# Last pass of a four-layer graph network: forward scan kept in PSUM, products on two engines, wider identity products

**Profile.** How to read it: one execution, slowest core, us unless ns; L and a number is a source line. 1 busy time by engine, 2 the same in 40 slices (tenths; PEclk the granted TensorE clock), 3 DMA queues, 4 the chain that set the end, 5 groups by cost and what they waited for, 6 DMA issues and landing times. The chain is left out here.

```text
span 6485.2 us, 99828 instructions
## 1 busy us (share of the span) xinstructions
PE 4192.4 (65%) x22438; PEld 3557.3 (55%) x22439; DVE 3893.3 (60%) x8429; ACT 2928.3 (45%) x7500; POOL 3943.2 (61%) x3835
## 2 busy tenths in 40 slices
PE   2344445444266656665657777777768888888883
PEld 1244444444155545554535555555558888888883
DVE  5355555555533333333546656566658999999998
ACT  1133333333211111111435555455538888888884
POOL 0566666664466556556256656566517888888884
PEclk9677667677577777777768778878889999999997
DMA  3444444443222222222011111111115555444442
GB/s 98 128 126 123 128 121 128 121 127 95 55 63 63 61 60 63 62 63 62 26 51 43 43 43 44 43 43 44 42 62 148 153 150 152 153 150 154 151 151 66
DMA packets 388980, 593.07 MB, mean 91 GB/s; under 512 B 114780, under 2 KB 217458, under 8 KB 388628
## 3 DMA queue, kind: packets, MB, share of 16 engines
q0 software_dynamic: 141696, 349.47, 19.6%
q1 hardware_dynamic: 242136, 238.10, 13.0%
q10 hardware_dynamic: 5052, 4.43, 0.3%
HBM read 561.50 MB, written 28.47 MB: 91 GB/s over the span
## 5 line engine op out<-in xcount | busy, mean ns | idle before, releaser
L927 DVE TENSOR_TENSOR acc<-acc,banks 128x256 f32 (+1 forms) x3520 | 1357.6, 386 | 2059.0 <-remote 915.5
L903 PE MATMUL banks<-e_rows,e_sel 128*128 128x256 f32 x3520 | 1016.3, 439 | 190.5 <-POOL e_rows L1441 176.1
L842 POOL DMA_INDIRECT e_rows<-up_t,e_index x800 | 786.1, 983 | 511.6 <-DVE e_msg L1247 283.2
L842 POOL DMA_INDIRECT e_rows<-x_t,e_index x800 | 768.1, 960 | 517.3 <-issue 225.2
L842 POOL DMA_INDIRECT e_rows<-kv_t,e_index x800 | 782.2, 978 | 486.4 <-DVE e_msg L1038 264.0
L842 POOL DMA_INDIRECT e_rows<-fsv_t,e_index x800 | 914.3, 1143 | 214.6 <-issue 154.9
L903 PEld LDWEIGHTS banks<-e_rows,e_sel 128*128 128x128 f32 x3520 | 741.5, 222 | 353.1 <-POOL e_rows L1441 226.7
L903 PE MATMUL banks<-e_msg,e_sel 128*128 128x137 f32 (+1 forms) x3520 | 880.3, 407 | 31.4 <-issue 23.2
L1004 PE MATMUL banks<-acc,e_sel_t 128*128 x1760 | 372.4, 379 | 761.6 <-DVE e_sel_t L971 542.4
L878 ACT ACTIVATE e_away<-node_iota,local 128x128 f32<-128x128 f32 x2640 | 845.4, 391 | 12.9 <-issue 6.6
L1095 ACT ACTIVATE e_rows<-banks,e_rows 128x128 f32<-128x128 f32 x880 | 249.3, 375 | 1181.6 <-remote 687.3
(11 more groups left out here) (197 smaller groups left out, 7532.3 us busy)
## 6 DMA issues: line engine op xcount, KB each, us to landing
e_near<-near_d SPq DMA_DIRECT2D x440, 258.0 KB
e_resets<-reset_d SPq DMA_DIRECT2D x220, 256.0 KB
e_attr<-in_attr_rows SPq DMA_DIRECT2D x880, 32.0 KB
e_rows<-kv_t,e_index POOLq DMA_INDIRECT x800
e_rows<-x_t,e_index POOLq DMA_INDIRECT x800
e_rows<-up_t,e_index POOLq DMA_INDIRECT x800
e_rows<-fsv_t,e_index POOLq DMA_INDIRECT x800
kv_t<-proj_kv SPq DMA_DIRECT2D x12, 512.0 KB, 5.0
```

What stands on the lines that cost most here:

```text
L842: G.indirect_dma_start(out=self.rows[:, u, i, 0:self.width], out_offset=None, in_=self.table, in_offset=bass.IndirectOffsetOnAxis(ap=index ...
L903: m = PE.matmul(bank[n_bank][:, col + at:col + at + rows.shape[1]], self.place_of_sel(g)[:, i, :], rows, start=True, stop=True)
L927: V.tensor_tensor(to, to, bank[n_bank][:, col:col + self.sums].unsqueeze(1), ALU.add).then_inc(self.s_added[i], 1)
```

**Starting point.**

| | before |
|---|---|
| median of 3 executions | 6485.64 us (6476.25 to 6494.73) |
| profiled execution, its own time | 6486.97 us |
| profiled execution, span | 6485.2 us |
| granted TensorE clock, mean over the span | 0.804 |
| busy: PE, DVE, ACT, POOL | 4192.4, 3893.3, 2928.3, 3943.2 us |
| first and last start of the backward scan | 4874.7 and 6386.8 us |

**Task.**

```python
f_src = (feat @ W_src.T + b_src).reshape(n, HEADS, OUT_FEATS)
f_dst = (feat @ W_dst.T + b_dst).reshape(n, HEADS, OUT_FEATS)
f_v = (feat @ W_v.T + b_v).reshape(n, HEADS, OUT_FEATS)
a = f_src[src] + f_dst[dst]
e = jnp.where(a >= 0, a, NEG_SLOPE * a)
seg_max = jax.ops.segment_max(e, dst, num_segments=n)
ex = jnp.exp(e - seg_max[dst])
seg_sum = jax.ops.segment_sum(ex, dst, num_segments=n)
rst = jax.ops.segment_sum(f_v[src] * (ex / seg_sum[dst]), dst, num_segments=n)
```

**Patch.** The forward scan writes its result back into the PSUM bank that it reads, and the backward scan reads that bank and writes the SBUF tile. The bank of the turned scores is doubled for this, and the bank of the differences halved. POOL multiplies the values of items 0 and 1 only and DVE those of items 2 and 3, with a semaphore for each, and the sums are split to match. The four identity products of 128 columns in two places become one of 512 columns. The exponential moves to lag 4, the shrink factor to lag 5, and the stages of an engine are reordered.

```diff
--- before.py
+++ after.py
@@ -893,9 +893,9 @@
                 return i, 0
             return GROUP // self.per_bank * g.at(self.turns) + i // self.per_bank, i % self.per_bank * self.sums
 
-        def scatter(self, g, parts):
-
-            for i in range(GROUP):
+        def scatter(self, g, parts, items=range(GROUP)):
+
+            for i in items:
                 n_bank, col = self.place(g, i)
                 if i % self.per_bank == 0 and g.old(self.turns):
                     PE.wait_ge(self.s_added[i + self.per_bank - 1], g.upto(-self.turns))
@@ -1276,11 +1276,11 @@
             minus, minus_node = ps.sb("minus", [P, P]), ps.sb("minus_node", [P, 1])
             apart = ps.sb("apart", [P, GROUP, P])
             s_resets = [ps.sem(f"resets{u}") for u in range(2)]
-            s_a, s_taken, s_l, s_turned, s_run, s_top, s_d, s_exp, s_msg = (
-                ps.sem(n) for n in ("a", "taken", "l", "turned", "run", "top", "d", "exp", "msg"))
+            s_a, s_taken, s_l, s_turned, s_run, s_top, s_d, s_exp, s_msg_g, s_msg_v = (
+                ps.sem(n) for n in ("a", "taken", "l", "turned", "run", "top", "d", "exp", "msg_g", "msg_v"))
             s_apart, s_gap, s_rise, s_shrink, s_first, s_f, s_others, s_scaled, start = (
                 ps.sem(n) for n in ("apart", "gap", "rise", "shrink", "first", "f", "others", "scaled", "start"))
-            B_A, B_L, B_D, B_F = (2, 3), 4, (5, 6), 7
+            B_A, B_L, B_D, B_F = (2, 3), (4, 5), 6, 7
             by_node = ByNode(ps, s_a, 2)
             distance, at_zero = ps.selector()
             V.memset(top[:, SPAN - 1, :], LOW).then_inc(start, 1)
@@ -1340,11 +1340,9 @@
                 if g.old(2):
                     PE.wait_ge(s_l, g.upto(-2))
                 for i in range(GROUP):
-                    to = bank[B_A[g.r2]][:, i * P:(i + 1) * P]
-                    PE.matmul(to, ident[:], ps.row(g)[:, i, 0:D], start=True, stop=False)
-                    m = PE.matmul(to, by_node.sel_t[:, g.r2, i, :], side(ds(tiles[i], 1)).rearrange("p a d -> p (a d)"),
-                                  start=False, stop=True)
-                m.then_inc(s_a, 1)
+                    PE.matmul(bank[B_A[g.r2]][:, i * P:(i + 1) * P], by_node.sel_t[:, g.r2, i, :],
+                              side(ds(tiles[i], 1)).rearrange("p a d -> p (a d)"), start=(i == 0), stop=False)
+                PE.matmul(quad(B_A[g.r2]), ident[:], ps.row(g)[:, :, 0:D], start=False, stop=True).then_inc(s_a, 1)
 
             def take(g):
                 A.wait_ge(s_a, g.upto(0))
@@ -1358,10 +1356,10 @@
 
             def by_channel(g):
                 PE.wait_ge(s_l, g.upto(0))
-                if g.old(1):
-                    PE.wait_ge(s_run, g.upto(-1))
+                if g.old(2):
+                    PE.wait_ge(s_top, g.upto(-2))
                 for i in range(GROUP):
-                    m = PE.transpose(bank[B_L][:, i * P:(i + 1) * P], ps.row(g)[:, i, 0:D], ident[:])
+                    m = PE.transpose(bank[B_L[g.r2]][:, i * P:(i + 1) * P], ps.row(g)[:, i, 0:D], ident[:])
                 m.then_inc(s_turned, 1)
 
             def top_before(g):
@@ -1372,16 +1370,16 @@
                 V.wait_ge(s_resets[g.r2], (g.turn(2) + 1) * 16)
                 if g.old(1):
                     V.wait_ge(s_top, g.upto(-1))
+                V.tensor_tensor_scan(bank[B_L[g.r2]], resets[:, g.r2, 0:EDGES], bank[B_L[g.r2]],
+                                     top_before(g), ALU.add, ALU.max).then_inc(s_run, 1)
+
+            def backward(g):
+                V.wait_ge(s_run, g.upto(0))
                 if g.old(SPAN):
                     V.wait_ge(s_d, g.upto(-SPAN))
                     V.wait_ge(s_rise, g.upto(1 - SPAN))
-                V.tensor_tensor_scan(top[:, g.at(SPAN)], resets[:, g.r2, 0:EDGES], bank[B_L],
-                                     top_before(g), ALU.add, ALU.max).then_inc(s_run, 1)
-
-            def backward(g):
-                V.wait_ge(s_run, g.upto(0))
                 V.tensor_tensor_scan(top[:, g.at(SPAN), ::-1], resets[:, g.r2, EDGES:0:-1],
-                                     top[:, g.at(SPAN), ::-1], LOW, ALU.add, ALU.max).then_inc(s_top, 1)
+                                     bank[B_L[g.r2]][:, ::-1], LOW, ALU.add, ALU.max).then_inc(s_top, 1)
 
             def shrinks(g):
 
@@ -1423,34 +1421,39 @@
 
             def below_top(g):
                 PE.wait_ge(s_top, g.upto(0))
-                if g.old(2):
-                    PE.wait_ge(s_exp, g.upto(-2))
+                if g.old(1):
+                    PE.wait_ge(s_exp, g.upto(-1))
                 for i in range(GROUP):
-                    to, of = bank[B_D[g.r2]][:, i * P:(i + 1) * P], slice(i * P, (i + 1) * P)
-                    PE.matmul(to, ident[:], ps.row(g)[:, i, 0:D], start=True, stop=False)
-                    m = PE.matmul(to, top[:, g.at(SPAN), of], minus[:], start=False, stop=True)
-                m.then_inc(s_d, 1)
+                    PE.matmul(bank[B_D][:, i * P:(i + 1) * P], top[:, g.at(SPAN), i * P:(i + 1) * P], minus[:],
+                              start=(i == 0), stop=False)
+                PE.matmul(quad(B_D), ident[:], ps.row(g)[:, :, 0:D], start=False, stop=True).then_inc(s_d, 1)
 
             def exps(g):
                 A.wait_ge(s_d, g.upto(0))
-                A.activation(ps.row(g)[:, :, 0:D], quad(B_D[g.r2]), ACT.Exp).then_inc(s_exp, 1)
-
-            def message(g):
-                G.wait_ge(s_exp, g.upto(0))
-                values = ps.row(g)[:, :, D:2 * D]
-                G.tensor_tensor(values, values, ps.row(g)[:, :, 0:D], ALU.mult).then_inc(s_msg, 1)
-
-            def sums(g):
-                PE.wait_ge(s_msg, g.upto(0))
+                A.activation(ps.row(g)[:, :, 0:D], quad(B_D), ACT.Exp).then_inc(s_exp, 1)
+
+            def message(engine, s_msg, items):
+                def stage(g):
+                    engine.wait_ge(s_exp, g.upto(0))
+                    values = ps.row(g)[:, items, D:2 * D]
+                    engine.tensor_tensor(values, values, ps.row(g)[:, items, 0:D], ALU.mult).then_inc(s_msg, 1)
+                return stage
+
+            def sums_a(g):
+                PE.wait_ge(s_msg_g, g.upto(0))
                 PE.wait_ge(ps.s_sel, g.upto(0))
-                ps.scatter(g, lambda i: [(0, ps.row(g)[:, i, :])])
-
-            ps.run([(0, gather), (2, load_resets), (5, message),
-                    (4, below_top), (1, both_ends), (5, factors), (2, by_channel), (5, sums),
-                    (5, distance), (5, at_zero), (2, take), (1, from_first), (5, exps), (4, shrinks), (5, at_firsts),
-                    (0, turn), (0, not_first),
-                    (6, scaled), (2, leaky), (3, forward), (6, ps.add(0, s_scaled)), (6, ps.add(1)), (6, ps.add(2)),
-                    (6, ps.add(3)), (3, backward)])
+                ps.scatter(g, lambda i: [(0, ps.row(g)[:, i, :])], (0, 1))
+
+            def sums_b(g):
+                PE.wait_ge(s_msg_v, g.upto(0))
+                ps.scatter(g, lambda i: [(0, ps.row(g)[:, i, :])], (2, 3))
+
+            ps.run([(0, gather), (2, load_resets), (5, message(G, s_msg_g, slice(0, 2))),
+                    (4, below_top), (1, both_ends), (2, by_channel), (5, factors), (5, sums_a), (5, sums_b),
+                    (5, distance), (2, take), (5, shrinks), (0, turn), (0, not_first), (1, from_first), (5, at_firsts),
+                    (5, at_zero), (4, exps),
+                    (2, leaky), (6, scaled), (6, ps.add(0, s_scaled)), (6, ps.add(1)), (6, ps.add(2)),
+                    (5, message(V, s_msg_v, slice(2, 4))), (6, ps.add(3)), (3, forward), (3, backward)])
 
     with root:
         setup()
```

**Outcome.** The kernel now needs 0.69% more time.

| | before | after |
|---|---|---|
| median | 6490.6 us (6476.25 to 6495.38) | 6529.89 us (6518.20 to 6560.13) |
| ratio to before, 95% interval | | 1.0069 [1.0052, 1.0087] |
| profiled execution, its own time | 6486.97 us | 6537.87 us |
| mean granted TensorE clock | 0.804 | 0.795 |

A forecast was written before the change was run, and what follows sets the result against it. DVE bounds the last pass: 6.94 - 1.53 + 0.47 = 5.88 us a step, then TensorE at 6.11 us; taken as 6.1 us, saving 0.84 x 220 = 185 us. Forecast 6300 us, range 6265 to 6375 us.

The forecast's parts named there:

- DVE bounds the pass, and the backward scan read from PSUM loses about 1.53 us, the price of POOL's multiply.: Last pass: DVE busy for 93% of a stretch, 6.94 us a step; moving the backward scan's read to PSUM saves 1.53 us.
- The rival in which the scan would stay at 2.79 us: Backward scan not faster, its resets still from SBUF, new multiply on top: 7.4 us a step, near 6590 us; slower 0.03.
- A DVE multiply of 256 columns adds at most 0.47 us, and may collide with POOL's half.: DVE's new half of the products: at most about 0.47 us a step; both operands in SBUF, so it may collide.
- Halving POOL's product only gives POOL room; with every engine close to its limit the step is 6.1 us.: POOL's 5.85 us a step less 0.64 us gives 5.2 us and issue gaps; step taken as 6.1 us, range 5.95 to 6.4.
- TensorE takes over as the bound.: After DVE's saving, TensorE bounds the last pass: busy 440.22 of 500 us, 6.11 us of a step at full clock.
- The new lags may add a short wait.: Reordered stages of the last pass: a possible short wait, given no size of its own, within steps of 5.95 to 6.4 us.
- The wider identity products are worth nothing.: TensorE's 512-column identity products stream as many columns as the narrow ones, so they were given no saving.

**Why the prediction was wrong.**

**The main cause** of the 0.7% is the split of the products over POOL and DVE. With all four items' products put back on POOL, and the rest of the change kept, the kernel took 6338.89 us against 6529.89 us: the split costs 191 us, more than the rest of the change gains. With narrow identity products in both kernels it costs 148 us (6572.14 against 6424.08).

- *DVE bounds the pass, and the backward scan read from PSUM loses about 1.53 us, the price of POOL's multiply.* Right for the scan. It measured 1.22 us after the change, against 2.79 us before, and DVE's busy time fell from 464 to 376 of 500 us. That DVE was the only bound was too simple: with the scan, the new lags and the new order alone the kernel took 6424.08 us, 68 us or some 0.3 us a step less. POOL was close behind: before the change its gathers, its products and the gaps in which it waits for nothing that the profile shows filled 956 of 1,000 us. The rival in which the scan would stay at 2.79 us, because its resets still come from SBUF, did not happen. The Trainium skill, page "SBUF — State Buffer", section "SBUF: two separate sides", says that DVE and GpSimd share a port pair as an exclusive lock, which a DVE operation with two SBUF inputs takes against a GpSimd operation that reads SBUF; the two lengths of this scan agree that the two engines hold each other up. The same passage says that whichever starts first keeps the ports and the other blocks; in this trace the scan started first in all 172 steps before the change, and it was the scan that grew, while POOL's multiply kept its 1.28 us.
- *A DVE multiply of 256 columns adds at most 0.47 us, and may collide with POOL's half.* The size was right, 0.42 us, and it never took more than 0.48 us. With all products on POOL, a useless multiply of this size was added on DVE: POOL's product stretched it to 0.79 us on average, and the kernel took 6340.64 us against 6338.89 us without it.
- *Halving POOL's product only gives POOL room; with every engine close to its limit the step is 6.1 us.* **This is the step that failed.** The forecast took the step to be the busy time of the fullest engine, and counted the split as 0.64 us off POOL and 0.47 us onto DVE; what the waits between the engines then cost it put at nothing. After the change 77 of 166 steps were indeed under 6.0 us, but 46 were over 8 us, in which ACT, DVE and POOL wait in a chain for TensorE's signals, and the mean was 7.20 us. With the products on POOL 1 step of 192 was that long and the mean was 6.22 us, within 0.12 us of the forecast; 6338.89 us is inside the forecast's range, though that kernel leaves out one part of the change that was forecast.
- *TensorE takes over as the bound.* Not in the kernel that does gain: with the products on POOL it is POOL, whose gathers, products and such gaps fill 998.5 of 1,000 us; the gaps alone, which the forecast left without a price, are 173 us, over 1 us a step. TensorE is busy for 488 of 500 us there, close behind. TensorE's load doesn't make the long steps either: with its identity products left out (scores and differences lack the gathered rows then) it was busy for 370 of 500 us, and 37 of 176 steps were still over 8 us.
- *The new lags may add a short wait.* They are not the cost: with the lags and orders of the change kept and the products on POOL, the long steps are gone.
- *The wider identity products are worth nothing.* Wrong, in the other direction. With narrow ones put back, the kernel with all products on POOL rose from 6338.89 to 6424.08 us (85 us), and the changed kernel from 6529.89 to 6572.14 us (42 us). The columns are the same, the number of products is not. With the products on POOL, TensorE loads weights 45 times a step with narrow ones and 33 times with wide ones, busy for 5.6 and 4.6 us of a step with it. That this is what the wide ones save fits, but no run shows it alone.

**How the split costs its time is settled only in part.** The standstill of a long step begins where TensorE's signals come late: in one of them six stages' signals came within 0.33 us, the first 7.5 us behind the recorded end of its product. Such a lag of over 3 us stands behind 30 of 165 of these products after the change and none of 189 with the products on POOL. Why the split makes the signals late, no run shows. It is not DVE's time and not the collision, since the useless multiply on DVE cost nothing. Letting half of TensorE's sums wait for that useless multiply, and nothing else, took the ratio from 0.9752 to 0.9858, about 69 us of 6490, and brought 9 long steps in 184: a wait of TensorE's in-order work for one more engine has a price. The way from 0.9858 to 1.0069 also halves POOL's product and makes DVE's multiply a needed one; which of these carries the rest was not told apart. With the split kept, an extra 0.34 us of useless work on POOL didn't help (1.0076), and taking DVE's half at the front of DVE's list left 1.0047. With all products on DVE, so that TensorE's sums wait for one engine, the ratio was 0.9925 and 19 of 180 steps were long: taking the products off POOL has a price even without a split. The split on top of the kernel before, without the rest of the change, was not run. That POOL's long product kept the engines in step fits the even steps, but it was only argued.

**What to carry to other kernels.**

When several engines of a software pipeline are each 80 to 95% busy, don't take the largest busy sum for the step: look at single steps, since here nearly half of them were faster than the forecast and over a quarter took 8 to 12 us. Moving half of an operation to another engine is not only a matter of its busy time; it adds a wait to an in-order engine, which cost 1.1% here with no needed work moved, so time it alone, apart from the gains that it comes with. Here the change without its split would have taken 2.3% off where the whole added 0.7%.

**What the runs showed of the hardware.**

- In a long step ACT took the scores 7.5 us after the end that the record gives for TensorE's product (5477.98 + 1.02 = 5479.00; ACT started at 5486.55), with nothing else that it waits for in the code. The product's signal is recorded at 5486.52, and those of the next five stages within 0.33 us of it, though their records take over 4 us: TensorE's signals came late and together, and the products had run before. The Trainium skill, page "Perfetto Trace Analysis", section "Tensor Engine Instruction (MATMUL, LD_WEIGHTS)", says that TensorE's end is estimated from the instruction's size while the semaphore goes out once PSUM has acknowledged the writes. A gap like this is possible by it, but the page gives no reason for microseconds, and no run here shows one.
- POOL's full product of 512 columns stretches DVE's multiply of two SBUF operands from 0.42 to 0.79 us on average, and keeps its own 1.29 us; POOL starts first there. In the changed kernel, DVE's half met POOL's half and had started first in 29 of 167 steps: there DVE's kept 0.42 us and POOL's grew from 0.73 to 0.84 us. POOL's first gather behind its product took 1.73 us while the SBUF scan ran in the kernel before; after, all gathers average 0.96 us (1.14 us before). POOL's groups before, from 5,000 to 6,000 us:

```profile
L842 POOL DMA_INDIRECT e_rows<-fsv_t,e_index x577 | 659.2, 1142 | 154.8 <-issue 111.9 <-PE banks L903 43.0
...
L1441 POOL TENSOR_TENSOR e_rows<-e_rows 128x512 f32<-128x512 f32 x145 | 185.0, 1276 | 2.6
```

- Half the columns did not halve POOL's product: 0.75 us for 256 columns, 1.29 us for 512 and 0.34 us for 64.
- Long steps also cost clock: from 5,500 to 6,000 us the granted clock was 0.96 after the change and 0.94 without the identity products, and 1.00 in the kernel with all products on POOL, whose steps are even.
